# Chosen experts only in the last layer, earlier row normalisation in the projections, and a perceptron over three blocks

## The chip, the cores and the metric

One NeuronCore of a Trainium2 chip runs one program. The metric is the device time of one execution in microseconds; a kernel's time is the median of its runs. The core has TensorE (PE in the profile, with PEld for its weight loads), VectorE (DVE), ScalarE (ACT), GpSimd (POOL), SyncE (SP) and 16 DMA engines. They run at the same time and wait for each other through semaphores.

## The reference

Four layers are applied to `x`, 6250 rows of 256 float32, each on the row-normalised `x` and each added to `x`:

```python
x = x + _L0_gnn_ref(_layernorm(x), src, dst, ...)      # two graph attention layers, 4 heads of 64
x = x + _L0_ffn_ref(_layernorm(x)[None], ...)[0]       # attention chooses 2 of 4 experts with weights
x = x + _L1_gnn_ref(_layernorm(x), src, dst, edge_weight, ...)
x = x + _L1_ffn_ref(_layernorm(x)[None], ...)[0]
```

The third is the weighted-sum layer. It adds up the rows of the neighbours, times the weights of the edges, adds the row itself, and sends the result through a perceptron:

```python
h = jnp.maximum(aggr @ W1 + b1, 0.0) @ W2 + b2
h = jnp.maximum(h, 0.0)
...
return (h - mean) * scale * jax.lax.rsqrt(var) + offset
```

The fourth chooses for each row the 2 of 8 experts with the best scores, with no weights, though the reference computes all eight and masks:

```python
_, idx = jax.lax.top_k(gate_scores, K)                 # K = 2, E = 8
mask = jax.nn.one_hot(idx, E, dtype=x.dtype).sum(axis=-2)
h = jax.nn.gelu(jnp.einsum('td,edh->teh', xf, W1) + b1[None], approximate=False)
y = jnp.einsum('teh,ehd->ted', h, W2) + b2[None]       # D = 256, H = 512
out = jnp.einsum('ted,te->td', y, mf)
```

## The kernel before

`x` stays in SBUF as `pg.X`, 49 blocks (NB) of 128 rows (P). The program is a row of phases. `Program.phase` ends each with a barrier of all engines and clears its semaphores on GpSimd (lines 96 to 102), so no phase overlaps the next. In order: three sorts of edges (`sd_`, `sf_`, `ss_`); row statistics and projection `p1_`, attention `g1_`, its finish, projection `p2_`, attention `g2_`, its finish; statistics, projection `p3_`, attention `g3_`, experts `e1_` with 4 experts; statistics, table `p4_`, weighted sums `g4_`, perceptron `m4_`; statistics, projection `p5_`, choice of experts `w5_`, experts `e2_` with 8; and the store. Within a phase each engine has its own list of instructions, written by hand, and `wait_ge` on semaphores joins them. `rolled` writes out the first blocks of a loop and leaves the rest to a loop of the sequencer, two blocks a pass.

**Projection** (`project`, p1, p2, p3, p5; p4 has no matrix). For block j DVE normalises the rows (L719; p2 copies them, L648), PE transposes them in two halves (L869), ACT copies the transposes out of PSUM (L893), PE multiplies by the weights (L880), ACT copies the products (L898) and DVE splits four columns of them in three (L666 to L669) and keeps eight others (L648), or, in p5, adds the bias (L834). SP stores the rows (L786). PE and ACT already take the transposes of block j+1 ahead of the products of block j. DVE does block j's normalisation and then the last step of block j-1.

**Experts** (`experts`). Weights of all experts are loaded first (L1525 to L1528). For a group of seven blocks DVE normalises, PE transposes, ACT copies (L1558). Then for each expert PE makes the hidden layer, transposed, with the weights as the stationary operand (L1589, `up`), ACT applies Gelu with its bias (L1566), PE makes the output (L1602, `down`), DVE adds the bias (L1545) and adds the output times the gate to `x` (L1548). PE does `up(e)` and then `down(e - 1)`. Every expert is computed for every row.

**Weighted sums** (`weighted_sums`). POOL gathers 128 rows of the table by an indirect DMA per chunk (L1663), DVE makes a one-hot matrix (L1681), PE multiplies (L1718), and DVE adds the result to the block whose number it reads from memory into a register (L1689, L1693). SP has no work after the loads of records.

**Perceptron** (`isomorphism_mlp`). Per block: `enter` on DVE (L719, L1779), transposes (L1849), copy (L1830), first products (L1855), Relu on ACT (L1834), second products (L1861), `leave` on DVE (bias L1785, Relu L1787, statistics L1789). PE does all three of its steps for block j before block j+1. Afterwards a loop over the 49 blocks does four operations of 256 columns, each waiting for the one before (L1816, L1819, L1821, L1823).

## Time and profile before

| | us |
|---|---|
| median of 3 runs | 11781.88 |
| the three runs | 11776.23 to 11784.46 |
| the profiled execution, its own time | 11780.55 |
| its span | 11778.8 |

| engine | busy us | share |
|---|---|---|
| PE | 8844.3 | 75% |
| DVE | 7624.1 | 65% |
| POOL | 5028.8 | 43% |
| ACT | 3977.4 | 34% |

The profile is one execution. Its page gives the busy time of each engine, the span in 40 slices with the granted clock of TensorE in tenths of 2.4 GHz (0.5 is 1.2 GHz), and the costliest groups of instructions by line. The trace behind it can be asked for any stretch. As the phases don't overlap, the shares of the whole span say little about one of them; each has to be read in its own window.

### The profile page before, as it was taken

The page shows a single profiled execution, that of the slowest core. Times are in us where ns is not written, and L with a number is a line of the kernel's source. Part 1 is how long each engine was busy: PE and PEld are TensorE (multiplying, and loading weights), DVE is VectorE, ACT ScalarE, POOL GpSimd, SP SyncE. Part 2 cuts the span into 40 slices and gives each one's busy share as a digit, 9 for nine tenths or more (in the row PEclk, how much of TensorE's full clock was granted, in tenths as well). Part 3 has the DMA queues.
Part 4 walks back from the last instruction along what each step waited for, and adds up shares of the span by engine and source line. Part 5 has one row for each costly group of instructions (what it writes and reads, how often), then busy time and mean ns, then how long its engine had stood idle before and what let it go on. Part 6 is the DMA issues. An engine that isn't in the chain of part 4 may idle for free. (4 is left out here: it accounts for less than half of the span.)

```text
span 11778.8 us, 185090 instructions
## 1 busy us (share of the span) xinstructions
PE 8844.3 (75%) x51832; PEld 6455.5 (55%) x52376; DVE 7624.1 (65%) x18962; ACT 3977.4 (34%) x12347; POOL 5028.8 (43%) x4906
## 2 busy tenths in 40 slices
PE   4353189379998379998278998879957886389999
PEld 2222169267776257777257777656633334256666
DVE  7879599279998478998578888752245554522222
ACT  1506212156666156666133333322200001022221
POOL 0707426067775067776056666530017772000000
PEclk8575565589999589999578888779976657599999
DMA  0000000034346134336011112850013332010000
GB/s 27 2 6 2 8 1 3 23 94 101 100 100 82 43 90 100 100 100 88 24 14 12 12 12 12 11 23 0 0 47 105 105 105 45 0 33 0 0 0 22
DMA packets 277369, 486.03 MB, mean 41 GB/s; under 512 B 107706, under 2 KB 181279, under 8 KB 276384
## 3 DMA queue, kind: packets, MB, share of 16 engines
q0 software_dynamic: 199840, 405.52, 19.9%
q1 hardware_dynamic: 76672, 70.49, 1.8%
q8 instruction: 366, 6.00, 0.2%
q14 instruction: 491, 4.02, 0.1%
HBM read 438.40 MB, written 37.53 MB: 40 GB/s over the span
## 5 line engine op out<-in xcount | busy, mean ns | idle before, releaser
L1004 POOL DMA_INDIRECT g_g<-table_gat,g_node x1976 | 2016.5, 1021 | 812.7 <-issue 521.0
L1297 PE MATMUL g_p_o<-g_msg,g_ohf 128*128 128x260 f32 (+1 forms) x6520 | 1373.1, 351 | 218.3 <-issue 217.4
L1004 POOL DMA_INDIRECT g_g<-table_ffn,g_node x1284 | 1235.7, 962 | 649.4 <-DVE g_msg L1105 337.2
L1261 PE MATMUL g_p_mx<-g_elt,headsel 128*128 128x128 bf16 x13040 | 1397.7, 235 | 93.8 <-issue 48.3
L1261 PEld LDWEIGHTS g_p_mx<-g_elt,headsel 128*128 128x128 bf16 x13040 | 1026.0, 106 | 562.7 <-issue 227.1
L1663 POOL DMA_INDIRECT g_g<-table_gin,g_node x844 | 804.3, 953 | 1207.5 <-DVE g_lane L660 950.6
L1297 PEld LDWEIGHTS g_p_o<-g_msg,g_ohf 128*128 128x128 f32 x6520 | 1072.0, 200 | 336.9 <-issue 247.8
L1545 DVE TENSOR_TENSOR e_t<-e_pd,e_b2s 128x256 f32<-128x256 f32 x588 | 249.6, 424 | 1469.2 <-PE e_pd L1602 1469.2
L1039 DVE TENSOR_REDUCE g_tf<-g_p_mx 128x4 f32<-128x2048 f32 x494 | 1126.4, 2280 | 34.0 <-PE g_p_mx L1263 22.0
L1263 PE MATMUL g_p_mx<-negbig,g_noh 128*128 128x512 bf16 x2716 | 1133.1, 417 | 6.1 <-issue 6.1
L1589 PE MATMUL e_pu<-e_yt,e_w1s 128*128 128x448 f32 x2688 | 1051.1, 551 | 6.6 <-ACT e_yt L1558 6.6
L1602 PE MATMUL e_pd<-e_w2s,e_hid 128*128 128x256 f32 x4704 | 1026.7, 379 | 0.0
L1718 PE MATMUL g_p_o<-g_g,g_oh 128*128 128x256 f32 x1688 | 865.6, 626 | 214.5 <-issue 114.9
L1274 PEld LDWEIGHTS g_p_g<-g_tab,g_oht 128*128 128x128 f32 x6520 | 868.4, 199 | 259.0 <-DVE g_tab L1082 238.1
L1218 ACT ACTIVATE g_msg<-g_g,g_msg 128x64 f32<-128x64 f32 x3952 | 988.9, 332 | 8.1 <-DVE g_msg L1098 8.1
L1602 PEld LDWEIGHTS e_pd<-e_w2s,e_hid 128*128 128x128 f32 x4704 | 894.8, 190 | 142.9 <-issue 26.0
L1274 PE MATMUL g_p_g<-g_tab,g_oht 128*128 128x8 f32 x6520 | 835.4, 255 | 157.0 <-DVE g_tab L1082 156.9
L1188 ACT ACTIVATE g_oht<-g_p_t 128x512 f32<-128x512 bf16 x815 | 486.8, 597 | 1380.5 <-PE g_p_t L1251 1378.8
L1566 ACT ACTIVATE e_hid<-e_pu,e_b1s 128x448 f32<-128x448 f32 x672 | 425.6, 633 | 1285.2 <-PE e_pu L1589 1245.7
L1589 PEld LDWEIGHTS e_pu<-e_yt,e_w1s 128*128 128x128 f32 x2688 | 522.3, 195 | 503.9 <-issue 488.8
L1718 PEld LDWEIGHTS g_p_o<-g_g,g_oh 128*128 128x128 f32 x1688 | 391.4, 283 | 688.3 <-DVE g_oh L1681 539.5
L1039 DVE TENSOR_REDUCE g_tm<-g_p_mx 128x4 f32<-128x1024 f32 x642 | 753.0, 1214 | 13.8 <-PE g_p_mx L1263 12.8
(473 smaller groups left out, 14507.9 us busy)
## 6 DMA issues: line engine op xcount, KB each, us to landing
g_g<-table_gat,g_node POOLq DMA_INDIRECT x1976
g_g<-table_ffn,g_node POOLq DMA_INDIRECT x1284, 2.7
g_g<-table_gin,g_node POOLq DMA_INDIRECT x844, 2.7
table_gat<-p_tb SPq DMA_DIRECT2D x98, 135.0 KB, 1.9
hidden_rows<-h SPq DMA_DIRECT2D x7, 896.0 KB, 4.0
h_again<-hidden_rows SPq DMA_DIRECT2D x7, 896.0 KB, 10.9
table_gin<-p_y SPq DMA_DIRECT2D x49, 128.0 KB, 1.7
X<-in_x SPq DMA_DIRECT2D x1, 6144.0 KB
```

Of the source, the lines that this page charges most:

```text
L1004: eng.indirect_dma_start(out=gath[i % NG][:, t, :], out_offset=None, in_=table, in_offset=bass.IndirectOffsetOnAxis(ap=node[:, i, t:t + 1] ...
L1039: eng.tensor_reduce(out, p_mx[:, TP * half:TP * (half + 1), :, :].rearrange("p t h e -> p h t e"), AX.XY, ALU.max).then_inc(s_mr, 1)
L1188: eng.activation(oht[r % 4][:, :, :], p_t[:, :, 0:P], ACT.Copy, bias=1.0, scale=-1.0)
L1218: last = eng.activation(msg[r % 2][:, t, h, 0:dh], gath[r][:, t, h * dh:(h + 1) * dh], ACT.Copy, scale=msg[r % 2][:, t, h, dh:W])
L1261: eng.matmul(p_mx[:, t, h, :], pg.headsel[:, h, :], elt[r % 2][:, t, :], start=(h == 0), stop=False, skip_group_check=True)
L1263: last = eng.matmul(p_mx[:, t, :, :], noh[r % 4][:, t, :], pg.negbig[:, :, :], start=False, stop=True, skip_group_check=True)
L1274: x = eng.matmul(p_g[:, t, 0:2 * HEADS], oht[r % 4][:, t, :], tab[r % 2][:, :, :], start=True, stop=True)
L1297: x = eng.matmul(p_o[r % 2][:, 0:HEADS * W], ohf[r % 4][:, t, :], msg[r % 2][:, t, :, :], start=(t == 0), stop=(t == T - 1))
L1589: last = eng.matmul(pu[u % 4][:, 0:HALF], w1s[:, e, k, f * P:(f + 1) * P], yt[:, k, half * HALF:(half + 1) * HALF], start=(k == 0), stop=( ...
L1602: last = eng.matmul(pd[u % 2][:, 0:D], hid[e % 2][:, f, j * P:(j + 1) * P], w2s[:, e, f, :], start=(f == 0), stop=(f == FC - 1))
L1663: eng.indirect_dma_start(out=gath[c % NG][:, :], out_offset=None, in_=table, in_offset=bass.IndirectOffsetOnAxis(ap=node[:, c:c + 1], axis ...
L1718: eng.matmul(p_o[c % NO][:, 0:D], oh[c % NO][:, :], gath[c % NG][:, :], start=True, stop=True).then_inc(s_o, 1)
```

## The change

1. `chosen_experts` takes the place of `experts` for `e2_`. From the 0/1 choice it computes for each row the two places that the row has in a list sorted by expert, each expert's part padded to whole tiles of 128 rows: 2 x 49 + 8 = 106 tiles. DVE normalises the blocks and POOL scatters each twice by indirect DMAs into DRAM (`rows_in`). When all are there, SP loads the tiles one by one, up to six ahead; per tile PE transposes the rows, multiplies them by the up weights of the tile's expert (rows stationary, 512 columns moving), DVE adds the bias, ACT applies Gelu, PE transposes the hidden layer in four parts, ACT copies it, PE multiplies by the down weights, DVE adds the bias and SP stores the tile (`rows_out`). The expert's number is read into a register by DVE and PE (`owned`) twice per tile each. When all are stored, POOL gathers the two outputs of each row and DVE adds them to `x`. These loops are written out, not rolled.
2. `weighted_sums` also clears `rows_in`: one memset on POOL and 16 stores on SP.
3. In `project` with a matrix DVE normalises block j+1 ahead of the last step of block j-1.
4. In `isomorphism_mlp` DVE enters block j+1 and leaves block j-2, PE does the transposes of block j+1, the first products of j and the second of j-1, ACT likewise; of the finish only the normalisation stays a loop over blocks, the scale, the offset and the addition to `x` go over seven blocks per operation.

```diff
@@ -843,9 +843,15 @@
                 extend()
             post = attend if att is not None else keep if score is not None else None

+            if w is not None:
+                normalise(0, 0, 0)
+
             def body(j, r, g):

-                normalise(j, r, g)
+                if w is None:
+                    normalise(j, r, g)
+                elif not isinstance(j, int) or j + 1 < NB:
+                    normalise(j + 1, 1 - r, g + r)
                 if post is None:
                     return
                 if isinstance(j, int):
+def chosen_experts(pg, tag, E, w1, b1, w2, b2, sel, rows_in, rows_out):
...
+            for r in range(RING):
+                eng.wait_ge(s_sc[r], 32 * uses(NB, RING, r))
+
+            def store(t):
+                eng.wait_ge(s_ob, t + 1)
+                eng.dma_start(rows_out[t * P:(t + 1) * P, :], ob[t % RL][:, :]).then_inc(s_st[t % RL], 16)
+
+            for t in range(NX):
+                wait(eng, s_ty, t - RL + 1)
+                eng.dma_start(yin[t % RL][:, :], rows_in[t * P:(t + 1) * P, :]).then_inc(s_ld[t % RL], 16)
+                if t >= RL - 1:
+                    store(t - RL + 1)
+            for t in range(NX - RL + 1, NX):
+                store(t)
+            for r in range(RL):
+                eng.wait_ge(s_st[r], 16 * uses(NX, RL, r))
+
+        @block.gpsimd
+        def _(eng):
+            eng.iota(tid[:, :], pattern=[[1, NX]], base=0, channel_multiplier=0,
+                     allow_small_or_imprecise_dtypes=True).then_inc(s_io, 1)
+            eng.wait_ge(s_pos, 2)
+            for j in range(NB):
+                r = j % RING
+                eng.wait_ge(s_y, j + 1)
+                for k in range(2):
+                    eng.indirect_dma_start(out=rows_in, out_offset=bass.IndirectOffsetOnAxis(ap=place[:, j, k:k + 1], axis=0),
+                                           in_=y[r][:, :], in_offset=None, bounds_check=NX * P - 1,
+                                           oob_is_err=False).then_inc(s_sc[r], 16)
+            for r in range(RL):
+                eng.wait_ge(s_st[r], 16 * uses(NX, RL, r))
+            for i in range(2 * NB):
+                r = i % RING
+                wait(eng, s_x, i - RING + 1)
+                eng.indirect_dma_start(out=y[r][:, :], out_offset=None, in_=rows_out,
+                                       in_offset=bass.IndirectOffsetOnAxis(ap=place[:, i // 2, i % 2:i % 2 + 1], axis=0))\
+                    .then_inc(s_ga[r], 16)
+
+        @block.vector
+        def _(eng):
...
+            for j in range(NB):
+                r = j % RING
+                wait(eng, s_sc[r], 32 * (j // RING))
+                normalised(eng, pg, y[r][:, :], pg.X, j).then_inc(s_y, 1)
+            eng.wait_ge(s_own, 1)
+            eng.wait_ge(s_w, 64)
+
+            def owned(t):
+                return eng.value_load(owneri[0:1, t:t + 1], min_val=0, max_val=E - 1)
+
+            def hidden_bias(t):
+                e = owned(t)
+                eng.wait_ge(s_up, t + 1)
+                wait(eng, s_ge, t - 1)
+                eng.tensor_tensor(hb[t % 2][:, :], pu[t % 2][:, :], b1s[:, bass.ds(e, 1), :].rearrange("p o f -> p (o f)"),
+                                  ALU.add).then_inc(s_hb, 1)
+
+            def output_bias(t):
+                e = owned(t)
+                eng.wait_ge(s_dn, t + 1)
+                wait(eng, s_st[t % RL], 16 * (t // RL))
+                eng.tensor_tensor(ob[t % RL][:, :], pd[t % 2][:, 0:D], b2s[:, bass.ds(e, 1), :].rearrange("p o d -> p (o d)"),
+                                  ALU.add).then_inc(s_ob, 1)
+
+            for i in range(NX + 2):
+                if i < NX:
+                    hidden_bias(i)
+                if i >= 2:
+                    output_bias(i - 2)
+            for i in range(2 * NB):
+                r = i % RING
+                x = pg.X[:, i // 2, :]
+                eng.wait_ge(s_ga[r], 16 * (i // RING + 1))
+                wait(eng, s_x, i)
+                eng.tensor_tensor(x, x, y[r][:, :], ALU.add).then_inc(s_x, 1)
+            eng.wait_ge(s_x, 2 * NB)
+
+        @block.scalar
+        def _(eng):
+            def rows(t):
+                eng.wait_ge(s_ty, t + 1)
+                wait(eng, s_up, t - 1)
+                eng.activation(yt[t % 2][:, :, :], py[t % 2][:, 0:2, :], ACT.Copy).then_inc(s_yt, 1)
+
+            def hidden(t):
+                eng.wait_ge(s_th, t + 1)
+                wait(eng, s_dn, t - 1)
+                eng.activation(ht[t % 2][:, :, :], ph[t % 2][:, :, :], ACT.Copy).then_inc(s_ht, 1)
+
+            rows(0)
+            for i in range(NX + 1):
+                if i >= 1:
+                    hidden(i - 1)
+                if i + 1 < NX:
+                    rows(i + 1)
+                if i < NX:
+                    eng.wait_ge(s_hb, i + 1)
+                    wait(eng, s_th, i - 1)
+                    eng.activation(hid[i % 2][:, :], hb[i % 2][:, :], ACT.Gelu).then_inc(s_ge, 1)
+
+        @block.tensor
+        def _(eng):
+            v = sel[:, :, :].rearrange("p j e -> p (j e)")
+            eng.matmul(pu[0][:, 0:NB * E], pg.before[:, :], v, start=True, stop=True)
+            eng.matmul(pu[1][:, 0:NB * E], pg.ones[:, :], v, start=True, stop=True).then_inc(s_pp, 1)
+
+            def owned(t):
+                return eng.value_load(owneri[0:1, t:t + 1], min_val=0, max_val=E - 1)
+
+            def transpose_rows(t):
+                eng.wait_ge(s_ld[t % RL], 16 * (t // RL + 1))
+                wait(eng, s_yt, t - 1)
+                for k in range(2):
+                    last = eng.transpose(py[t % 2][:, k, :], yin[t % RL][:, k * P:(k + 1) * P], pg.ident[:, :])
+                last.then_inc(s_ty, 1)
+
+            def up(t):
+                e = owned(t)
+                eng.wait_ge(s_yt, t + 1)
+                wait(eng, s_hb, t - 1)
+                for k in range(2):
+                    last = eng.matmul(pu[t % 2][:, :], yt[t % 2][:, k, :],
+                                      w1s[:, bass.ds(e, 1), k, :].rearrange("p o f -> p (o f)"),
+                                      start=(k == 0), stop=(k == 1))
+                last.then_inc(s_up, 1)
+
+            def transpose_hidden(t):
+                eng.wait_ge(s_ge, t + 1)
+                wait(eng, s_ht, t - 1)
+                for f in range(FC):
+                    last = eng.transpose(ph[t % 2][:, f, :], hid[t % 2][:, f * P:(f + 1) * P], pg.ident[:, :])
+                last.then_inc(s_th, 1)
+
+            def down(t):
+                e = owned(t)
+                eng.wait_ge(s_ht, t + 1)
+                wait(eng, s_ob, t - 1)
+                for f in range(FC):
+                    last = eng.matmul(pd[t % 2][:, 0:D], ht[t % 2][:, f, :],
+                                      w2s[:, bass.ds(e, 1), f, :].rearrange("p o d -> p (o d)"),
+                                      start=(f == 0), stop=(f == FC - 1))
+                last.then_inc(s_dn, 1)
+
+            eng.wait_ge(s_w, 64)
+            eng.wait_ge(s_own, 1)
+            transpose_rows(0)
+            for i in range(NX + 2):
+                if i < NX:
+                    up(i)
+                if 1 <= i <= NX:
+                    transpose_hidden(i - 1)
+                if i + 1 < NX:
+                    transpose_rows(i + 1)
+                if i >= 2:
+                    down(i - 2)
+
+            eng.wait_ge(s_ze, 1)
+            parts = cleared.rearrange("(p r) d -> p (r d)", p=P)
+            for k in range(16):
+                eng.dma_start(parts[:, k * ZC:(k + 1) * ZC], zero[:, :]).then_inc(s_cl, 16)
+            eng.wait_ge(s_cl, 256)

         @block.gpsimd
         def _(eng):
+            eng.memset(zero[:, :], 0.0).then_inc(s_ze, 1)
             eng.wait_ge(s_dec, 1)
             for c in range(ncol):
                 wait(eng, s_o, c - NG + 1)
...

+            enter(0, 0, 0)
+
             def body(j, r, g):
-                enter(j, r, g)
-                if not (isinstance(j, int) and j == 0):
-                    leave(j - 1, 1 - r)
+                if not isinstance(j, int) or j + 1 < NB:
+                    enter(j + 1, 1 - r, g)
+                if not isinstance(j, int) or j >= 2:
+                    leave(j - 2, r)
             rolled(eng, NB, 2, body)
-            leave(NB - 1, (NB - 1) % 2)
+            for j in (NB - 2, NB - 1):
+                leave(j, j % 2)
             eng.wait_ge(s_bn, NB)
             c = Chain(eng, s_c)
             mean, rstd = pg.mean[:, :], pg.rstd[:, :]
@@ -1811,29 +2092,39 @@
             c.do(eng.reciprocal(rstd, rstd))
             with eng.Fori(0, NB) as j:
                 v = blk(acc, j)
-                x = blk(pg.X, j)
-                f = j * 3
                 eng.tensor_scalar(v, v, pg.mean[:, bass.ds(j, 1)], pg.rstd[:, bass.ds(j, 1)], ALU.subtract,
                                   ALU.mult).then_inc(s_f, 1)
-                eng.wait_ge(s_f, f + 1)
-                eng.tensor_tensor(v, v, rows[:, 1, :], ALU.mult).then_inc(s_f, 1)
-                eng.wait_ge(s_f, f + 2)
-                eng.tensor_tensor(v, v, rows[:, 2, :], ALU.add).then_inc(s_f, 1)
-                eng.wait_ge(s_f, f + 3)
-                eng.tensor_tensor(x, x, v, ALU.add)
+            G = 7
+            for q in range(NB // G):
+                v = acc[:, q * G:(q + 1) * G, :]
+                eng.wait_ge(s_f, NB)
+                eng.tensor_tensor(v, v, rows[:, 1:2, :].broadcast_to([P, G, D]), ALU.mult).then_inc(s_sc, 1)
+            for q in range(NB // G):
+                v = acc[:, q * G:(q + 1) * G, :]
+                eng.wait_ge(s_sc, q + 1)
+                eng.tensor_tensor(v, v, rows[:, 2:3, :].broadcast_to([P, G, D]), ALU.add).then_inc(s_of, 1)
+            for q in range(NB // G):
+                x = pg.X[:, q * G:(q + 1) * G, :]
+                eng.wait_ge(s_of, q + 1)
+                eng.tensor_tensor(x, x, acc[:, q * G:(q + 1) * G, :], ALU.add)

...
+            def inputs(j, r):
                 eng.wait_ge(s_tp, j + 1)
                 wait(eng, s_m1, j - 1)
                 eng.activation(at[:, r, :, :], pt[r][:, :, 0:P], ACT.Copy).then_inc(s_at, 1)
+
+            def body(j, r, g):
+                if not isinstance(j, int) or j + 1 < NB:
+                    inputs(j + 1, 1 - r)
                 eng.wait_ge(s_m1, j + 1)
                 wait(eng, s_m2, j - 1)
                 for f in range(2):
                     last = eng.activation(h1[:, r, f, :], p1[r][:, f, 0:P], ACT.Relu, bias=b1s[:, f:f + 1])
                 last.then_inc(s_h1, 1)
             eng.wait_ge(s_w, 112)
+            inputs(0, 0)
             rolled(eng, NB, 2, body)
             eng.wait_ge(s_va, 1)
             eng.activation(pg.rstd[:, :], pg.rstd[:, :], ACT.Sqrt).then_inc(s_sq, 1)
@@ -1842,12 +2133,23 @@
         def _(eng):
             eng.wait_ge(s_w, 112)

-            def body(j, r, g):
+            def transposes(j, r):
                 eng.wait_ge(s_a, j + 1)
                 wait(eng, s_at, j - 1)
                 for k in range(2):
                     last = eng.transpose(pt[r][:, k, 0:P], a[:, r, k * P:(k + 1) * P], pg.ident[:, :])
                 last.then_inc(s_tp, 1)
+
+            def second(j, r):
+                eng.wait_ge(s_h1, j + 1)
+                wait(eng, s_b2, j - 1)
+                for k in range(2):
+                    last = eng.matmul(p2[r][:, 0:D], h1[:, r, k, :], w2s[:, k, :], start=(k == 0), stop=(k == 1))
+                last.then_inc(s_m2, 1)
+
+            def body(j, r, g):
+                if not isinstance(j, int) or j + 1 < NB:
+                    transposes(j + 1, 1 - r)
                 eng.wait_ge(s_at, j + 1)
                 wait(eng, s_h1, j - 1)
                 for f in range(2):
@@ -1855,12 +2157,11 @@
                         last = eng.matmul(p1[r][:, f, 0:P], w1s[:, k, f * P:(f + 1) * P], at[:, r, k, :],
                                           start=(k == 0), stop=(k == 1))
                 last.then_inc(s_m1, 1)
-                eng.wait_ge(s_h1, j + 1)
-                wait(eng, s_b2, j - 1)
-                for k in range(2):
-                    last = eng.matmul(p2[r][:, 0:D], h1[:, r, k, :], w2s[:, k, :], start=(k == 0), stop=(k == 1))
-                last.then_inc(s_m2, 1)
-            rolled(eng, NB, 2, body)
+                if not isinstance(j, int) or j >= 1:
+                    second(j - 1, 1 - r)
+            transposes(0, 0)
+            rolled(eng, NB, 2, body, lead=2)
+            second(NB - 1, (NB - 1) % 2)

...
-            weighted_sums(pg, "g4_", NCOL, table, rec["src"], bmap["src"], acc)
+            weighted_sums(pg, "g4_", NCOL, table, rec["src"], bmap["src"], acc, rows_in)
...
-            experts(pg, "e2_", 8, ins["L1_ffn_W1"], ins["L1_ffn_b1"], ins["L1_ffn_W2"], ins["L1_ffn_b2"], gate)
+            chosen_experts(pg, "e2_", 8, ins["L1_ffn_W1"], ins["L1_ffn_b1"], ins["L1_ffn_W2"], ins["L1_ffn_b2"], gate,
+                           rows_in, rows_out)
```

## Rows read from the trace of the kernel before

**Rows 1.** The page: the span; TensorE's granted clock in 40 slices, tenths.
```profile
span 11778.8 us, 185090 instructions
...
PEclk8575565589999589999578888779976657599999
```

**Rows 2.** Busy time by window: p1, p2, p3, g4, m4 loop, m4 finish, p5, e2.
```profile
core 0: us, PE busy (x) PEld busy (x) DVE busy (x) ACT busy (x) POOL busy (x), PEclk, DMA share, GB/s
2115.80:2371.20 255.40, 122.74 (x294) 73.35 (x294) 64.60 (x305) 37.89 (x98) 0.00 (x0) 0.51 0.08 29
3911.50:4158.70 247.20, 121.59 (x294) 72.75 (x294) 58.80 (x305) 37.89 (x98) 0.00 (x0) 0.51 0.09 30
5743.30:5933.30 190.00, 68.00 (x294) 61.00 (x294) 62.43 (x305) 28.10 (x98) 0.00 (x0) 0.50 0.03 4
...
8848.00:9848.90 1000.90, 809.22 (x1571) 365.56 (x1570) 540.80 (x1569) 0.00 (x0) 746.00 (x783) 0.61 0.38 103
9848.90:10041.50 192.60, 123.54 (x674) 94.72 (x674) 95.80 (x241) 48.48 (x145) 0.00 (x0) 0.95 0.02 5
10049.20:10145.70 96.50, 0.00 (x0) 0.00 (x0) 82.75 (x196) 0.00 (x0) 0.00 (x0) 0.50 0.00 0
10174.60:10292.10 117.50, 66.15 (x294) 61.07 (x294) 28.10 (x98) 18.77 (x49) 0.00 (x0) 0.50 0.00 0
...
10305.90:11755.00 1449.10, 1392.28 (x5026) 956.57 (x5026) 375.35 (x833) 320.07 (x511) 0.00 (x0) 0.97 0.02 7
```

**Rows 3.** The chain that ended last, in order of time: start us, us, engine, line.
```profile
10343.05 26.79 PE e_pu L1589 x64
10369.85 12.09 PE e_pd L1602 x56
10381.93 12.03 PE e_pu L1589 x32
```

**Rows 4.** Groups of instructions by line: count, busy us, mean ns, idle before.
```profile
L1188 ACT ACTIVATE g_oht<-g_p_t 128x512 f32<-128x512 bf16 x815 | 486.8, 597 | 1380.5 <-PE g_p_t L1251 1378.8 <-issue 1.7
L1566 ACT ACT_TABLE_LOAD x14 | 18.0, 1283 | 0.2
...
L1545 DVE TENSOR_TENSOR e_t<-e_pd,e_b2s 128x256 f32<-128x256 f32 x392 | 166.4, 424 | 969.6 <-PE e_pd L1602 969.6
```

**Rows 5.** Groups of POOL: gathers of 1 KB rows and scatters of records.
```profile
L1663 POOL DMA_INDIRECT g_g<-table_gin,g_node x844 | 804.3, 953 | 1207.5 <-DVE g_lane L660 950.6 <-issue 187.7 <-PE g_p_o L1718 69.2
L592 POOL DMA_INDIRECT records_ffn<-sf_code,sf_dest x289 | 366.5, 1268 | 97.3 <-issue 82.9 <-POOL sf_code L586 14.4
```

**Rows 6.** DMA issues of the page: KB each, us from issue to landing.
```profile
table_gat<-p_tb SPq DMA_DIRECT2D x98, 135.0 KB, 1.9
```

**Rows 7.** Timeline of one block of the perceptron: PE's 128- and 256-column matmuls.
```profile
9941.00 1.16 PE L1855 MATMUL m_p<-m_at,m_w1s 128*128 128x128 f32 x8 [0.47 <-ACT m_at L1830]
9942.87 1.13 PE L1861 MATMUL m_p<-m_w2s,m_h 128*128 128x256 f32 x4 [0.71 <-ACT m_h L1834]
```

**Rows 8.** One line of the aggregation: DVE's register load, ns min/median/max.
```profile
L1689 DVEq TENSOR_LOAD <-g_bmap x844: 297/302/326, 8770.9 to 9845.9; - x169
L1689 DVEq FUSED_REGOPS  x844: 190/190/190, 8771.3 to 9846.2; - x169
```

**Rows 9.** Timeline of one block of p1 (start us, us, engine, line).
```profile
2250.90 0.41 DVE L719 TENSOR_SCALAR p_y<-X,mean,rstd 128x256 f32 x1 [0.57 <-DVE erp L648]
...
2251.85 2.02 PE L880 MATMUL p_pf<-p_wt,p_yt 128*128 128x272 f32 x4
...
2253.91 0.39 ACT L898 ACTIVATE p_tb<-p_pf 128x264 f32<-128x264 f32 x1 [1.43 <-PE p_pf L880]
...
2255.36 0.17 DVE L648 TENSOR_SCALAR erp<-p_pf 128x8 f32 x1 [0.16 <-DVE p_tb L669]
2255.81 0.41 DVE L719 TENSOR_SCALAR p_y<-X,mean,rstd 128x256 f32 x1 [0.28 <-DVE erp L648]
```

**Rows 10.** A group of the attention's finish: DVE over 1792 columns.
```profile
L1354 DVE TENSOR_TENSOR f_z<-f_z,f_br 128x1792 f32<-128x1792 f32 x7 | 14.2, 2024 | 0.2
```

109 lines of the change are left out of this document (106 added, 3 removed).

## The prediction, made before the change was run

> **What bounds the kernel now.** I read the page's slices of the granted clock first (near full in the experts and attention, half in the short stages) [rows 1], then busy time by stage [rows 2]. The program is a row of phases with barriers between them, so each stage counts by itself and its time is its window. The largest window that the change touches is the last layer of experts, 1449.1 us with PE busy 1392 and the clock at 0.97 [rows 2]. Its chain alternates 32 up matmuls in 12.03 us and 56 down matmuls in 12.09 us [rows 3]: PE is the only limit, and all eight experts are computed for every block. The other touched windows are bound by a round trip through engines: p1, p2, p3 and p5 take 255.4, 247.2, 190.0 and 117.5 us at a clock of 0.50, that is 1.2 GHz, with PE busy less than two thirds; the perceptron's loop takes 192.6 us with PE 123.5 and DVE 95.8, and its finish 96.5 us of DVE alone [rows 2].
>
> **The last expert layer.** Removed: 1449.1 us. Added, in series, because each part waits for the whole of the one before:
> (a) Places. Some 20 small DVE operations on 392 to 848 columns. The 256-column addition is 0.42 us [rows 4], so about 0.5 us each and 10 us; with the barrier 12. The weight loads no longer hold up the start, since the scatters below hide them.
> (b) Scatter: 49 x 2 = 98 indirect DMAs on POOL. The nearest rows are the scatters of the sort, mean 1.27 us, with an idle time of 0.3 us between them (82.9 us over 289); the gathers of 1 KB rows are 0.95 us plus 0.3 [rows 5]. Bounds 98 x 1.25 = 123 and 98 x 1.6 = 157; I take 147, nearer to the scatter row, since these too write DRAM. SP loads nothing before all have landed: 3 us, then 3 for the first load of 128 KB (135 KB lands in 1.9 us [rows 6]) and the first transposes.
> (c) 106 tiles (98 + 8). One float32 product is two matmuls, as the counts show (56 for 7 blocks of 4 chunks). Up: 4 matmuls of 512 columns; 448 take 12.03 / 32 = 0.376, so 0.43 each and 1.72 us. Down: 8 of 256 columns at 12.09 / 56 = 0.216, 1.73 us [rows 3]. Six transposes of 128 columns: eight matmuls of that width take 1.16 us including the last one's latency [rows 7], 0.12 apart, 0.72 us. PE sum 4.17 us a tile. ACT has two copies and a Gelu: 0.60 us for 512 columns [rows 4], 0.6 + 0.4 + 0.6 = 1.6. DVE has a 512- and a 256-column addition, 0.85 + 0.42 at most. Both hide. SP moves 256 KB a tile, 60 GB/s, where the aggregation moves 103 GB/s at a DMA share of 0.38 [rows 2]; a load is queued behind the store of five tiles earlier, and still leaves two tiles ahead of its use. PE's order puts other groups between a group and the answer it needs, 2 to 4 us against round trips of 1.6 to 2, so it should not wait.
> New on PE are two register loads per tile. On DVE one is 0.30 us plus 0.19 of register work [rows 8]. They sit in the sequencer, behind which six or eight matmuls should be queued. Lower bound nothing (a gain is excluded, nothing is removed), upper bound 2 x 0.49 = 1.0 us a tile, 104 us in all; I take 0.13. So 4.3 us, 106 x 4.3 = 456 us, plus 5 to drain and store the last tile.
> (d) Gather: 98 x 1.25 = 123 us by the gather row [rows 5], then 4 for the last landing and addition; the additions to X hide.
> Sum: 12 + 147 + 6 + 456 + 5 + 123 + 4 = 753, which is 696 less.
> By the Trainium skill (DMA: Bandwidth & Descriptors, "Latency and other measured facts") a register load from memory has a floor of about 0.6 us, which is an estimate of 2 x 106 x 0.6 = 127 us if all were exposed; the row of this trace has 0.30, and the sum goes by the row.
> ScalarE's tables: Copy behind Gelu could need a load of 1.283 us each way. In this trace the loads stand once per pass of a loop (14 for 672 Gelus, [rows 4]), and the new stage is unrolled, so I count none; with two per tile ACT would need 4.2 us, about PE's own time, so the price is under 50 us.
>
> **Clearing rows in the aggregation.** 14 MB of stores on SP (now idle there) and a memset on POOL ahead of the first gather, where POOL waits anyway (950.6 us of its idle time until the first lane list [rows 5]). DMA is used to 0.38 and 16 gathers are in flight. Nothing; at worst 20 us if the gathers slow while the 14 MB pass.
>
> **Projections.** DVE now normalises block j+1 before it finishes block j-1, so the transposes of the next block no longer wait for the end of the one before. p1 now, one block from 2250.90 to 2255.81: normalise 0.41, matmuls start at 2251.85 and take 2.02, copy 0.39 from 2253.91, split and keep to 2255.53, 0.28 to the next, 4.91 us [rows 9]. After it this round serves two blocks, 2.5 us each at 1.2 GHz. PE then would be busy 0.48 + 1.81 = 2.3 of 2.5 us, so I expect the clock to go to 2.4 GHz as in the stages that are that busy; then DVE binds: normalise 0.41, split 1.23, gaps of 0.3 to 0.5, 2.1 us. I take 2.2: 49 x 2.7 = 133 each for p1 and p2. For p3 (now (190 - 12) / 49 = 3.63) 2.1 us: 74. For p5 (now (117.5 - 6) / 49 = 2.27; new limits are DVE about 1.0 and PE at 1.2 GHz 1.3) 1.2: 52. Together 392; at 1.2 GHz throughout 345.
>
> **Perceptron.** Now 3.74 us a block at a clock of 0.95. DVE is busy 95.8 / 49 = 1.96 us for five operations [rows 2]; with five gaps of 0.1 it is 2.5. PE needs 8 x 0.11 + 4 x 0.216 + 2 x 0.11 = 2.0 [rows 7]. With three blocks under way DVE binds: 49 x (3.74 - 2.5) = 61. Finish: 196 operations in 96.5 us become 49 of 0.42 plus loop work (between 0.42 and 0.70 a pass, I take 0.55, 27 us) and 21 of 1792 columns at 2.02 us [rows 10], 42: 69, so 27 less. Together 88.
>
> **The sum** against the profiled execution: 696 + 392 + 88 = 1176 less. Its span is 11778.8 us and its own time 11780.55, 1.3 below the median of 11781.88. 11780.6 - 1176 = 10604.6; with the 1 us to the median, 10606.
>
> **Rivals.** (1) Register loads exposed on PE. For: PE has none today, so no row shows its queue running past one. Against: the loads of the trace run beside the instruction in front of them. Price up to 104 - 14 = 90 us: 10695. (2) The projections stay at 1.2 GHz. For: all four are at 0.50 now. Against: the perceptron has 0.95 with PE issuing barely half of the time. Price 47: 10653. (3) The tile loop runs at a mixed clock, as the aggregation, which shows 0.61 while PE waits between small groups [rows 2]. For: four groups with waits a tile. Against: PE has no wait of length. Each dense group begins slowly after the transposes (64 matmuls in 26.79 us where 2 x 12.03 is the usual [rows 3]), so the clock does answer to short pauses. Price 4.17 / 0.61 - 4.3 = 2.5 us a tile, 268 us: 10875.
> The Trainium skill (TensorE: Matmul & The Clock Gate, "A second HAM failure mode: psum-queue depth-cycling") describes this third case, a clock that swings because PE idles briefly between groups; the perceptron's 0.95 speaks against it.
> (4) Slower than before: the scatters and gathers of whole rows through DRAM wait for each transfer to land instead of being issued at 1.25 to 1.6 us. It decides from 1176 / 196 = 6.0 us more each, some 7.5; the rows show 0.95 and 1.27 with eight and more in flight [rows 5], so this would need something that the trace has nowhere. At 9 us: 12040. (5) The change does not do what it says: the tiles are not fewer. 106 fixed tiles stand in the code against 392 block-expert pairs, so this is excluded. (6) All small terms fall well: scatters at 1.25, projections at their limits: 10550.
>
> **Chances.** Forecast with its small spreads 0.60; (1) 0.14; (2) 0.12; (3) 0.06; (4) 0.01; (6) 0.07. The range takes in the forecast, (1), (2) and (6): 10490 to 10740. A difference under 0.2%, about 24 us, could not be told from no change here; 1176 us is fifty times that, so faster 0.985, same 0.005, slower 0.01.
>
> **What would show it.** PE's matmuls in the tile loop 4.3 us a tile with idle time near nothing and a clock above 0.9; the first transposes of rows some 165 us behind the start of the stage; POOL busy on both sides of the tile loop and idle in it; no table loads in it; p1 and p2 about 120 us long with a clock well above 0.5; the perceptron's DVE idle on PE near nothing. Wrong would make it: PE idle by "issue" in the tile loop (register loads), a clock near 0.6, scatters above 1.6 us apart.

## The result and the profile after

| | before | after |
|---|---|---|
| median, us | 11783.17 of 4 runs | 10563.46 of 4 runs |
| lowest and highest | 11776.23 to 11797.35 | 10560.53 to 10565.22 |
| profiled execution, its own time | 11780.55 | 10565.22 |
| its span | 11778.8 | 10563.3 |

The ratio of the times is 0.8963, with a 95% interval from 0.8948 to 0.8979. The forecast was 10606, in a range from 10490 to 10740.

The page of the changed kernel: the span and the granted clock in 40 slices, as in [rows 1].

```profile
span 10563.3 us, 179416 instructions
...
PEclk8566565589999979999967888887799765567697
```

The same windows as in [rows 2], in the changed kernel: p1, p2, p3, the perceptron's loop, its finish, p5, and the whole of e2.

```profile
core 0: us, PE busy (x) PEld busy (x) DVE busy (x) ACT busy (x) POOL busy (x), PEclk, DMA share, GB/s
2116.90:2236.50 119.60, 72.04 (x294) 44.83 (x294) 62.62 (x305) 37.72 (x98) 0.00 (x0) 0.93 0.18 61
3776.80:3891.60 114.80, 69.82 (x294) 43.47 (x294) 56.73 (x305) 36.71 (x98) 0.00 (x0) 0.93 0.19 64
5477.90:5585.30 107.40, 67.92 (x294) 61.05 (x294) 60.33 (x305) 28.18 (x98) 0.00 (x0) 0.50 0.05 7
9514.00:9634.50 120.50, 106.21 (x674) 86.07 (x675) 92.05 (x237) 48.76 (x145) 0.00 (x0) 0.98 0.00 0
9635.00:9706.00 71.00, 2.04 (x10) 1.28 (x8) 65.01 (x87) 0.87 (x3) 0.00 (x0) 0.53 0.00 0
9736.60:9803.00 66.40, 61.76 (x294) 59.20 (x294) 28.12 (x98) 18.82 (x49) 0.00 (x0) 0.50 0.00 0
9816.80:10537.90 721.10, 442.90 (x1912) 308.85 (x1912) 190.83 (x380) 148.94 (x319) 189.73 (x197) 0.80 0.29 91
```

All touched stages fell except g4, which only has the clearing added. From the end of one phase to the end of the next, in the two traces (us):

| stage | before | after | less | forecast |
|---|---|---|---|---|
| p1 | 255.1 | 119.9 | 135 | 133 |
| p2 | 246.5 | 115.0 | 132 | 133 |
| p3 | 189.8 | 107.7 | 82 | 74 |
| g4, with the clearing | 1100.1 | 1099.9 | 0 | 0 |
| m4 | 296.0 | 201.5 | 95 | 88 |
| p5 | 117.3 | 66.8 | 51 | 52 |
| e2 | 1449.2 | 721.1 | 728 | 696 |

These add up to 1222; the untouched stages are 7 us longer in all, each by less than 3, so the profiled executions differ by 1215.3. The forecast was 1176.

Inside e2, the windows of the places, the scatters, the first tile, the tiles and the gathers:

```profile
core 0: us, PE busy (x) PEld busy (x) DVE busy (x) ACT busy (x) POOL busy (x), PEclk, DMA share, GB/s
9817.30:9829.00 11.70, 2.86 (x4) 1.05 (x4) 8.68 (x20) 0.00 (x0) 0.11 (x1) 0.50 0.93 325
9831.00:9956.00 125.00, 0.00 (x0) 0.00 (x0) 20.16 (x46) 0.00 (x0) 95.33 (x98) 0.50 0.43 157
9960.00:9972.00 12.00, 9.67 (x19) 4.32 (x20) 1.38 (x2) 4.00 (x7) 0.00 (x0) 0.58 0.16 49
9972.00:10399.00 427.00, 427.00 (x1876) 300.82 (x1875) 116.09 (x208) 144.64 (x313) 0.00 (x0) 1.00 0.21 63
10405.00:10538.00 133.00, 0.00 (x0) 0.00 (x0) 41.70 (x98) 0.00 (x0) 93.42 (x98) 0.51 0.33 97
```

In the fourth line PE is busy for all of the 427 us at a clock of 1.00: the tiles are bound by PE alone. In the second and the last POOL sets the pace with its indirect DMAs: DVE, which normalises or adds, waits for them, and PE and ACT have nothing to do.

Groups of e2 by line, columns as in [rows 4]:

```profile
L1843 PE MATMUL e_pu<-e_w1s,e_yt 128*128 x424 | 203.1, 602 | 2.0 <-ACT e_yt L1804 2.0
L1721 POOL DMA_INDIRECT expert_rows_in<-e_y,e_place x98 | 96.1, 980 | 43.3 <-issue 28.0 <-DVE e_y L719 15.2
L1729 POOL DMA_INDIRECT e_y<-expert_rows_out,e_place x98 | 93.4, 953 | 478.3 <-DMA expert_rows_out<-e_ob 448.8 <-issue 28.7 <-DVE X L1796 0.9
```

A tile by the timeline (start us, us, engine, line):

```profile
10199.49 0.38 PE L1835 MATMUL e_py<-ident,e_yin 128*128 128x128 f32 x2
...
10199.71 1.89 PE L1860 MATMUL e_pd<-e_w2s,e_ht 128*128 x8
...
10201.44 1.88 PE L1843 MATMUL e_pu<-e_w1s,e_yt 128*128 x4
...
10203.15 0.60 PE L1852 MATMUL e_ph<-ident,e_hid 128*128 128x128 f32 x4
...
10203.59 0.38 PE L1835 MATMUL e_py<-ident,e_yin 128*128 128x128 f32 x2
```

From one pair of transposes to the next it is 4.10 us, and no group shows an idle time ahead of it.

The register loads of PE's two sequencers are in the trace of one line (count, ns min/median/max, first and last start):

```profile
L1829 PEldq TENSOR_LOAD <-e_owneri x212: 295/301/494, 9960.4 to 10399.0; - x106
L1829 PEldq FUSED_REGOPS  x212: 151/151/171, 9961.0 to 10399.3; - x106
```

Each tile has two, of 0.30 us with 0.15 of register work and a check behind it. With the small gaps between them that is 0.59 us of the sequencer's time for each. In the 427 us none of it shows as a gap on PE.

### The profile page after: what moved, and what is told of

Same layout as the page of the kernel before. It is cut to its first block and busy times, and to the rows that moved or that the text cites. A ratio compares the mean times of both kernels' runs of the same rounds, so it can differ in the third digit from the quotient of the medians.

```text
span 10563.3 us, 179416 instructions
## 1 busy us (share of the span) xinstructions
PE 7798.2 (74%) x48718; PEld 5752.3 (54%) x49262; DVE 7411.1 (70%) x18383; ACT 3807.1 (36%) x12155; POOL 5226.8 (49%) x5104
## 5 line engine op out<-in xcount | busy, mean ns | idle before, releaser
L1968 DVE TENSOR_TENSOR acc_gin<-acc_gin,g_p_o 128x256 f32 x844 | 355.5, 421 | 495.1 <-PE g_p_o L1993 481.7
L1033 DVE TENSOR_TENSOR g_noh<-count,g_lane 128x512 bf16<-128x512 f32 x815 | 563.7, 693 | 3.9 <-issue 3.5
L1097 DVE TENSOR_TENSOR g_z<-g_p_g,g_g 128x32 f32<-128x32 f32 x815 | 156.2, 192 | 580.5 <-PE g_p_g L1280 579.5
L1123 DVE SCALAR_TENSOR_TENSOR acc<-acc,g_corr,g_p_o 128x65 f32 x1976 | 542.5, 277 | 25.4 <-PE g_p_o L1303 21.5
L1202 ACT ACTIVATE g_ohf<-g_noh 128x512 f32<-128x512 bf16 x815 | 499.3, 613 | 0.7 <-issue 0.3
L567 PE MATMUL ss_p_w<-ss_valw,ss_ohpf 128*128 128x68 f32 x1664 | 449.4, 421 | 23.2 <-ACT ss_ohpf L495 23.2
```

Source lines behind the costliest of these rows:

```text
L1033: eng.tensor_tensor(noh[r % 4][:, :, :], pg.count[:, :].unsqueeze(1).broadcast_to([P, T, P]), lo.unsqueeze(2).broadcast_to([P, T, P]), ALU ...
L1123: last = eng.scalar_tensor_tensor(out=a, in0=a, scalar=corr[r % 4][:, h:h + 1], in1=p_o[r % 2][:, h * W:(h + 1) * W], op0=ALU.mult, op1=AL ...
L1202: eng.activation(ohf[r % 4][:, :, :], noh[r % 4][:, :, :], ACT.Copy, bias=1.0, scale=-1.0)\
```

## The experiments

### Each part alone

x1, x2, x3, x7, x8 and x11 were executed four times each, x4, x5, x6, x9 and x10 once. The four executions of the changed kernel lie within 5 us.

The kernel before with one part of the change: (x1) the last expert layer and the clearing of its rows, (x2) the order in the projections, (x3) the perceptron. The core of x2's edit, in `project`:

```diff
+            if w is not None:
+                normalise(0, 0, 0)
...
-                normalise(j, r, g)
+                if w is None:
+                    normalise(j, r, g)
+                elif not isinstance(j, int) or j + 1 < NB:
+                    normalise(j + 1, 1 - r, g + r)
```

> The kernel before with the expert part of the change alone (chosen experts and the clearing of their rows). Theory (the parts add up, since barriers part the stages): the last stage goes from 1449 to 721 us and nothing else moves, so 728 us less than the kernel before, about 11055 us. Rival (the clearing slows the aggregation, or the parts lean on each other): the aggregation's 1100 us grow by 20 us or more, or the sum of the three parts alone misses the whole, 1220 us, by more than 25 us.

> The kernel before with the earlier normalisation in the projections alone. Theory: p1, p2, p3 and p5 become 120, 115, 108 and 67 us as in the changed kernel, 400 us less, about 11383 us. Rival (part of that gain comes from what the other parts leave behind, such as the clock of TensorE at a stage's start): p1 and p2, which run ahead of everything else that changed, gain the same 267 us, but p5 stays above 80 us.

> The kernel before with the perceptron's part alone. Theory: the stage goes from 296 to 202 us, about 95 us less, 11688 us, and DVE is the one that limits the loop at 2.4 to 2.5 us a block. Rival (PE limits, since it takes three steps of different blocks in turn): the loop stays above 2.8 us a block and the stage above 215 us.

| | us | ratio, 95% interval | stages |
|---|---|---|---|
| x1 | 11064.48 | 0.9381 [0.9365, 0.9397] | e2 719.7, g4 1102.1 |
| x2 | 11390.37 | 0.9660 [0.9644, 0.9676] | p1 119.2, p2 113.8, p3 107.5, p5 67.3 |
| x3 | 11695.21 | 0.9921 [0.9904, 0.9937] | m4 201.9 |

Against the 11789.01 of these runs the parts save 724.5, 398.6 and 93.8 us, 1217 together, where the whole saves 1219.7. So the parts don't touch each other, and each stage that a part shortens has in its own kernel the length that it has in the whole, within 1.5 us. x1 also shows that the clearing costs nothing: its g4 is 2 us longer than in the kernel before, but x2 and x3, which clear nothing, have 1102.1 and 1102.3 too. In x2 p5 took 67.3 us and not more than 80, so its rival falls. x3's stage took 201.9 us and not more than 215, so its rival falls too.

### What keeps the fourth projection at 1.2 GHz (x4)

In the changed kernel p5 has PE busy 61.76 of 66.4 us, and the clock stays at 0.50. p1 and p2 have PE busy less of their time and get 0.93. The products of p1 are 272 columns wide, those of p5 only 8. x4 is the changed kernel with p5's weights widened by 120 columns of zeros, so that each product moves 128:

```diff
+WIDE = 128
...
+    if score is not None:
+        cols = WIDE
...
+                eng.memset(wt[:, :, width:cols], 0.0).then_inc(s_wx, 1)
```

> The changed kernel, with the products of p5 widened from 8 to 128 columns (the 120 new ones are zeros that nobody reads). In the changed kernel p5 takes 66.5 us at a clock of 0.50 with PE busy 61.8 us, while p1 with products of 272 columns got 0.93. Theory (the granted clock follows the width of what streams through the array and not the busy share): with 128 columns the clock rises above 0.8, PE falls well below 60 us, and p5 becomes DVE's, 50 to 58 us, although PE does more. Rival (the stage is too short, or its waits keep the clock down): the clock stays at 0.50 and p5 stays at 66 us or grows by a few us.

The kernel took 10551.92 us, and p5 56.0 instead of 66.8. Its window, and a group of its products there, then the same group of the changed kernel:

```profile
9736.60:9787.00 50.40, 38.44 (x273) 33.17 (x274) 23.34 (x91) 17.58 (x46) 0.00 (x0) 0.94 0.00 0
...
L891 PE MATMUL p_pf<-p_wt,p_yt 128*128 128x128 f32 x196 | 32.7, 291 | 0.1
```

```profile
L886 PE MATMUL p_pf<-p_wt,p_yt 128*128 128x8 f32 x196 | 42.4, 328 | 0.0
```

Sixteen times the columns, and each product ends sooner, because the clock is 0.94 instead of 0.50. PE is then busy for 76% of the window, against 93%. Apart from the memset of the zeros ahead of the loop only the width of the products differs between the two, and with it the clock went from one level to the other some 8 us into the stage. The expectation also said that p5 would become DVE's. That isn't shown: DVE is busy less than half of the window and waits 0.68 us for PE's products once in two blocks.

### The same for the third projection (x10)

p3's products are 32 columns wide and its clock is 0.50 as well. Its weights were widened to 128 columns in the same way:

```diff
+    wide = 128 if width == 16 else cols
...
-                    last = eng.matmul(pf[r][:, 0:cols], yt[:, r, k, :], wt[:, k, :], start=(k == 0), stop=(k == 1))
+                    last = eng.matmul(pf[r][:, 0:wide], yt[:, r, k, :], wt[:, k, :], start=(k == 0), stop=(k == 1))
```

> The changed kernel with the third projection's products widened from 32 to 128 columns (96 columns of zeros that nobody reads). In the changed kernel this stage takes 107.7 us at a granted clock of 0.50. Theory A: DVE's chain of 2.0 to 2.1 us a block binds. Then the clock rises above 0.8 as it did with the fourth projection's wide products, and the stage stays at 107.7 within 4 us; the kernel within 10 us of 10563. Theory B: PE's round trip at 1.2 GHz binds. Then the stage falls below 100 us, and the kernel below 10555.

The kernel took 10563.90 us, the stage 109.7. The stage in four stretches:

```profile
5473.30:5500.00 26.70, 13.04 (x65) 10.45 (x66) 13.93 (x73) 6.14 (x21) 0.00 (x0) 0.69 0.05 7
5500.00:5530.00 30.00, 20.43 (x89) 16.20 (x87) 17.13 (x86) 8.44 (x29) 0.00 (x0) 0.61 0.05 7
5530.00:5560.00 30.00, 20.82 (x86) 16.82 (x87) 16.85 (x86) 8.25 (x29) 0.00 (x0) 0.56 0.05 8
5560.00:5583.20 23.20, 14.68 (x58) 11.75 (x56) 11.99 (x63) 5.37 (x19) 0.00 (x0) 0.50 0.05 8
```

Both theories missed something. Theory A's clock is wrong: it is 0.69 at the start, a mean of stretches at both levels, and 0.50 at the end, not above 0.8. Its time is right, 109.7 within the 4 us: the stretch at 0.61 has 86 DVE operations in 30 us and the one at 0.56 also 86, so the pace doesn't follow the clock, and theory B falls. DVE's part of a block, read from the changed kernel's p3 (the first rows are one block, the last starts the third):

```profile
5519.77 0.41 DVE L719 TENSOR_SCALAR p_y<-X,mean,rstd 128x256 f32 x1 [0.73 <-DVE erp_ffn L648]
5520.10 0.16 DVE L666 CAST p_tb<-p_tb 128x4 bf16<-128x4 f32 x1
...
5521.00 0.17 DVE L648 TENSOR_SCALAR erp_ffn<-p_pf 128x8 f32 x1
...
5521.45 0.41 DVE L719 TENSOR_SCALAR p_y<-X,mean,rstd 128x256 f32 x1 [0.28 <-DVE erp_ffn L648]
...
5523.87 0.41 DVE L719 TENSOR_SCALAR p_y<-X,mean,rstd 128x256 f32 x1 [0.73 <-DVE erp_ffn L648]
```

Two blocks take 4.10 us, and the idle time of DVE ahead of a normalisation, 0.73 and 0.28, is put down to its own operation before. DVE's own list of six operations a block binds, with the gaps in it; a faster PE doesn't shorten it. Why the clock sank during the stage stays open, and so does why the same width gave p5 0.94 and p3 not.

### How many register loads PE's sequencer hides (x5, x6)

The changed kernel with one and with three further loads behind each of the two of a tile, so four and eight per tile on PE; they load the same number, and nobody uses it.

```diff
+                for _ in range(1):        # three in x6
+                    eng.value_load(owneri[0:1, t:t + 1], min_val=0, max_val=E - 1)
```

> The changed kernel with each of PE's two register loads per tile doubled (the extra value isn't used). In the changed kernel the tiles are 4.10 us apart with PE never idle in them. A load with its register work takes PE's sequencer 0.59 us there. Theory (the sequencer runs ahead of the matmuls and has spare time): tiles stay within 4.1 to 4.3 us and the kernel within 20 us of 10563. Rival (the loads just fit, so any more is exposed): 2 x 0.59 = 1.2 us a tile more, 125 us, about 10690.

> The changed kernel with four times PE's register loads, six more per tile. Theory (the sequencer has 1 to 2 us a tile to spare, then binds): 6 x 0.59 = 3.5 us more work for it, of which 1.5 to 2.5 us a tile show, so 160 to 270 us more, 10720 to 10830. Rival (each load is hidden behind the matmuls queued in front of it, however many): under 50 us more. Rival (all exposed): 375 us more, 10940.

x5 took 10563.37 us, e2 720.9: two more loads per tile cost nothing. x6 took 10805.74 us, e2 971.4, which is 250 more, 2.3 us a tile, inside the band of its theory. PE in one tile of x6, and its groups in e2:

```profile
10199.72 1.99 PE L1862 MATMUL e_pd<-e_w2s,e_ht 128*128 x8 [0.61 <-ACT e_ht L1809]
10202.92 1.98 PE L1845 MATMUL e_pu<-e_w1s,e_yt 128*128 x4 [1.22 <-issue]
...
10206.13 0.48 PE L1862 MATMUL e_pd<-e_w2s,e_ht 128*128 x1 [0.57 <-ACT e_ht L1809]
```

```profile
L1845 PE MATMUL e_pu<-e_w1s,e_yt 128*128 x424 | 212.2, 623 | 132.9 <-issue 132.3 <-ACT e_yt L1804 0.6
```

The tile is 6.41 us long, and what stands ahead of the up products is "issue": the matmuls wait for nothing but the sequencer. The 0.6 us ahead of the down products are put down to ACT's copy of the hidden layer. In x6 the loads of a group of four start 0.65 us apart, so eight of them are some 5.2 us of sequencer time in a tile (an estimate from this trace), more than the 4.10 that PE's work takes. So the mechanism of rival 1 exists, and lies above four loads per tile; the two of the change are below it. A tile with six was not run.

The Trainium skill (DMA: Bandwidth & Descriptors, "Latency and other measured facts") has a floor of about 0.6 us for such a load. Here the load itself is 0.30 us, and 0.59 us pass from its start to the end of its check. With two per tile neither price counts, since both lie beside matmuls.

### Why a scatter took 0.98 us and not 1.27 (x9)

The prediction priced a scatter by the sort's, 1268 ns [rows 5]. The changed kernel shows 980. In x9 DVE does, behind each normalisation of the scatter stretch, two operations of the sort's kind:

```diff
+                for _ in range(2):
+                    c.do(eng.tensor_tensor(busy[:, :, :], pg.count16[:, :].unsqueeze(1).broadcast_to([P, 8, P]),
+                                           pg.count16[:, 0:8].unsqueeze(2).broadcast_to([P, 8, P]), ALU.is_equal))
```

> In the changed kernel's last expert stage a scatter of rows takes 0.98 us on POOL, where the sort's scatters take 1.27 us. Here two f16 operations of 128 x 1024 on DVE, of the kind that the sort runs beside its scatters, are added behind each of the 49 normalisations of the scatter stretch; they compute nothing that is used. Theory A: the sort's scatters are slower because DVE is busy beside them. Then the mean of the 98 scatters rises to 1.15 to 1.35 us, and the stage grows by 15 to 30 us. Theory B: the price belongs to the form of the transfer (short records, many columns of codes). Then the mean stays at 0.95 to 1.02 us. DVE's own chain, 2 x 1.2 + 0.45 = about 2.9 us a block against 2.56 of two scatters, can lengthen the stage by up to 17 us in either case, so the mean duration of one scatter decides and not the time: A 10580 to 10595, B 10563 to 10582.

The kernel took 10573.61 us, e2 734.4, 13.3 more. The scatters by line in x9 (ns min/median/max), then the same of the changed kernel:

```profile
L1722 POOL DMA_INDIRECT expert_rows_in<-e_y,e_place x98: 979/1068/1213, 9826.2 to 9964.0; - x98
```

```profile
L1721 POOL DMA_INDIRECT expert_rows_in<-e_y,e_place x98: 979/979/1022, 9831.1 to 9955.8; - x98
```

The mean in x9 is 1095 ns, which is in neither band: above the 1.02 of theory B, below the 1.15 of theory A. The added f16 work of DVE does lengthen POOL's indirect DMAs, by 0.115 us each, 11 of the 13 us. That is 40% of the 0.288 between 980 and 1268.

The trace of the kernel before settles whether the rest lies in the form of the transfer. These are the same scatters of the same sort, first while DVE is busy 379 of 399 us (mean 1338 ns), then in 63 us in which no other engine has any work (mean 973 ns):

```profile
L592 POOL DMA_INDIRECT records_ffn<-sf_code,sf_dest x234: 971/1464/1744, 891.6 to 1289.9; - x117
L592 POOL DMA_INDIRECT records_ffn<-sf_code,sf_dest x49: 971/972/992, 1299.8 to 1362.9; - x49
```

With the same records the sort's scatter takes 0.97 us once nothing runs beside it, so theory B falls: all of the 0.29 us came from the work beside the scatters. x9's two operations bring back 0.115 of it. Which of the sort's other operations, or of the other engines, bring the rest was not tried. And not all work of DVE does it: beside the tiles of x11's last layer, where DVE adds and normalises in f32, 69 scatters took 977 to 981 ns, while its gathers took from 947 to 1090 ns.

### Taking the scatters and gathers off the path (x7, x8, x11)

In the changed kernel PE stands idle for 125 us while POOL scatters and for 123 while it gathers. x7 splits the blocks of e2 in two parts, 25 and 24, each with its own rows in DRAM and its own 8 spare tiles. The second part's scatters go beside the tiles of the first, the first part's gathers beside those of the second:

```diff
+    PARTS = ((0, 25), (25, NB))
+    TP = [2 * (hi - lo) + E for lo, hi in PARTS]
...
-                eng.wait_ge(s_sc[r], 32 * uses(NB, RING, r))
+                eng.wait_ge(s_sc[r], 32 * uses(PARTS[0][1], RING, r))
...
+                if t == TA:
+                    for r in range(RING):
+                        eng.wait_ge(s_sc[r], 32 * uses(NB, RING, r))
```

x8 also gives the first expert layer, which until then computed all four experts for every row, the whole scheme in two parts, with the gate's weight multiplied in behind the gather. It has the wide products of x4 too, and the rows are cleared in the third attention. x11 is x8 with three parts:

```diff
-    PARTS = ((0, 25), (25, NB))
+    PARTS = ((0, 12), (12, 37), (37, NB))
```

> The changed kernel with the last layer cut into two halves of the blocks (25 and 24), each with its own sorted tiles (58 + 56 = 114 instead of 106) and its own tensors in DRAM: the scatters of the second half run beside the tiles of the first, the gathers of the first half beside the tiles of the second. In the changed kernel the stage has 721 us: 12 for the places, 128 of scatters, 435 of tiles and 130 to gather, one after the other. Theory (PE's tiles are the bound and POOL's transfers hide beside them): 12 + 64 + 5 + 114 x 4.10 = 467 + 5 + 66 = 619 us, 102 less, kernel 10461. Rival (DMA traffic or the extra work of DVE slows the tiles by 0.5 us and more): the tiles take over 525 us and the stage 680 or more.

> The same halves in both layers of experts: the layer with 4 experts and weights gets the scheme too (54 + 52 = 106 tiles; the weight is applied in the addition to x, and the clearing of rows moves to the third attention), and p5 has products of 128 columns, of which 120 are zeros. Theory: the first experts' stage goes from 760 to 12 + 64 + 5 + 435 + 5 + 66 = 587 us plus some 8 us for the choice as a phase and the weights, 165 less; p5 11 less; with the 102 of the last layer 10563 - 278 = 10285. Rival (the clearing disturbs the attention, where POOL's gathers and DVE are busy): the third attention's 1939 us grow by 20 or more.

> The version with both expert layers in two parts, 10296 us, with three parts of 12, 25 and 12 blocks instead of 25 and 24: only the first 12 blocks' scatters stand ahead of the tiles and only the last 12 blocks' gathers behind them, for 8 more tiles in each layer. Theory A: a part costs 8 tiles x 4.10 = 33 us and takes away 26 scatters ahead (26 x 1.28 = 33) and 24 gathers behind (24 x 1.25 = 30): the last expert stage goes from 624.6 to about 594 us, the first from 593.9 to about 560, the kernel to about 10230 (10200 to 10255). Theory B: DVE, with up to two additions and 1.5 normalisations per tile beside the products' additions, or a scatter that lands late, holds the tiles up: the tiles are more than 4.3 us apart and nothing is gained, 10280 or more.

| | us | ratio, 95% interval | e2 | e1 |
|---|---|---|---|---|
| changed kernel | 10563.46 | 0.8963 [0.8948, 0.8979] | 721.1 | 761.8 |
| x7 | 10466.5 | 0.8880 [0.8865, 0.8895] | 624.8 | 759.5 |
| x8 | 10296.42 | 0.8739 [0.8724, 0.8753] | 624.6 | 593.9 |
| x11 | 10214.58 | 0.8667 [0.8653, 0.8682] | 592.8 | 545.8 |

x7 was expected at 619 us for e2 and 10461 in all, and has 624.8 and 10466.5, so its rival (680 or more) falls. x8 was expected at 10285 and has 10296; its third attention is 1941.3 us long where the changed kernel has 1939.2, so the clearing doesn't disturb it.

Windows of x11's last expert stage; the second to the fourth are tiles:

```profile
9595.50:9655.00 59.50, 15.81 (x43) 7.96 (x44) 25.45 (x84) 5.46 (x10) 29.89 (x31) 0.57 0.74 271
9655.00:9800.00 145.00, 145.00 (x639) 102.09 (x638) 51.73 (x104) 48.88 (x106) 74.43 (x77) 1.00 0.42 135
9800.00:9950.00 150.00, 150.00 (x658) 105.74 (x658) 48.86 (x98) 51.29 (x111) 15.16 (x16) 1.00 0.26 79
9950.00:10130.00 180.00, 180.00 (x792) 126.94 (x791) 64.11 (x128) 61.22 (x132) 48.34 (x48) 1.00 0.33 100
10130.00:10188.30 58.30, 16.02 (x72) 11.53 (x70) 18.64 (x43) 4.50 (x9) 24.89 (x26) 0.68 0.24 74
```

PE is busy for all of 475 us at full clock while POOL scatters and gathers beside it, so x11's theory B falls. Its theory A holds for e2 (592.8 against about 594). For e1 it said 560, and 545.8 came: it charged 8 more tiles where a part adds only one tile per expert, 4 x 4.10 = 16 us, and 593.9 + 16 - 63 = 547. x11 is faster than both kernels, 349 us below the changed one.

## Why the prediction held, step by step

**The bound of e2.** PE was the only limit of the layer before, and fewer tiles are what moved it: 728 us less against 696. The parts, in order:

| part of e2 | forecast | measured | read from |
|---|---|---|---|
| places, barrier | 12 | 14.3 | stage start 9816.8 to the first scatter, 9831.1 |
| 98 scatters | 147 | 125.7 | to the end of the last, 9956.8 |
| landing, first load | 6 | 3.6 | to the first transposes, 9960.4 |
| 106 tiles | 456 | 442 | to the end of the last products, 10402.3 |
| drain | 5 | 3.2 | to the first gather, 10405.5 |
| 98 gathers | 123 | 123.0 | to the end of the last, 10528.5 |
| last landing, addition, end | 4 | 9.4 | to the end of the stage, 10537.9 |

**Mis-sized: the scatters.** Term (b) took 1.5 us from the sort's row; its lower bound, 123, from the gathers, was near the true price, 98 x (0.98 + 0.30) = 125. The step chose the row by what the operation does (it writes DRAM). The mean of that row, 1.27 us, holds the work that ran beside it, which e2 lacks: the sort's own scatters take 0.97 us where nothing runs beside them, and x9 brings a part of the difference back. The landing and first load came in 3.6 us, where 3 + 3 was taken.

**Mis-sized: the tiles.** The step put PE's sum at 4.17 us a tile and added 0.13 for register loads. The trace has 4.10 and no gap: the transposes take 0.11 each, not 0.12, and the loads nothing (x5 has room for two more). The step's upper bound for a load, 0.49 us, added durations only; with the gaps of the sequencer it is 0.59. 106 x 4.10 = 435 leaves some 7 us for the start at 1.2 GHz, which the forecast had nowhere. It is the third of the windows of e2 above, 12 us at a clock of 0.58.

**Too small: the end of e2.** The last addition ends at 10530.8, and the stage closes 7.1 us later; before, the last operation ended at 11754.6 and the stage at 11755.0. The barrier waits for POOL there, by the line of its DRAIN in that stretch (ns min/median/max, start):

```profile
L96 POOLq DRAIN  x1: 17042/17042/17042, 10520.7 to 10520.7; - x1
```

It ends at 10537.7, 9.2 us behind POOL's last gather, and the other engines pass the barrier at 10537.9. In the kernel before POOL has nothing to do in this stage. x7, x9 and x11 show the same, a DRAIN of 17.0 us that ends 6.4 to 7.0 us behind the last addition. So this stage, which ends with POOL's gathers, pays some 7 us at its barrier, which the forecast had nowhere. Why the DRAIN lasts so long stays open.

**Copy, Gelu and tables; the clearing.** No price was counted for either, and none came: ScalarE loaded a table once in e2, and g4 is as long as before, with 16 stores of 848 KB in it. POOL's wait for the first lane list did cover the memset.

**Projections.** The step that DVE's order was what PE waited for held in all four. p1 and p2 took 2.14 and 2.04 us a block (2.2 forecast) and went to a clock of 0.93, as the step said. p3's pace was 2.05 (2.1 forecast) with 7 us around it, not 12. In p5 the forecast 1.2 us a block is the 1.27 of the trace, near the 1.3 that the step gave PE at 1.2 GHz, and not DVE's 1.0. x4 then comes to the other limit in length, though not by DVE: at a clock of 1.00 two blocks take 2.10 us. The step "PE then would be busy 2.3 of 2.5 us, so I expect the clock to go to 2.4 GHz" is where the reason was weaker than the outcome: it gave the right clock for p1 and p2, but by the same reason p5, with PE busy 93%, should have had it, and it stayed at 0.50. The clock of p1 and p2 was in part luck.

**Perceptron.** 2.48 us a block (2.5 forecast) in the loop, bound by DVE, which waits for PE 10.3 us in all:

```profile
9569.88 0.48 DVE L2056 SCALAR_TENSOR_TENSOR m_a<-m_y,m_e,acc_gin 128x256 f32<-128x256 f32 x1
...
9572.04 0.48 DVE L2056 SCALAR_TENSOR_TENSOR m_a<-m_y,m_e,acc_gin 128x256 f32<-128x256 f32 x1
...
9572.78 0.42 DVE L2062 TENSOR_TENSOR acc_gin<-m_p,m_rows 128x256 f32 x1 [0.25 <-PE m_p L2147]
...
9574.84 0.48 DVE L2056 SCALAR_TENSOR_TENSOR m_a<-m_y,m_e,acc_gin 128x256 f32<-128x256 f32 x1
```

The finish, groups by line; the three of 1792 columns are as long as [rows 10]:

```profile
L2095 DVE TENSOR_SCALAR acc_gin<-acc_gin,mean,rstd x49 | 20.2, 412 | 4.7 <-DVE rstd L2092 0.4
L2101 DVE TENSOR_TENSOR acc_gin<-acc_gin,m_rows 128x1792 f32<-128x1792 f32 x7 | 13.6, 2019 | 0.0
```

A pass of the normalisation takes 0.41 and 0.1 of idle time, 25 us in all, where 27 were taken. The loop gave back 63 us and the finish 31, where 61 and 27 were forecast.

**The rivals.** (1) Register loads exposed: x5 says no for two and for four loads, x6 yes for eight. (2) Projections at 1.2 GHz: true of p3 and p5, not of p1 and p2. For p3 it was no loss, since DVE binds (x10), so the price of 47 us was too high for it; for p5 it costs 10.8 us (x4). (3) A mixed clock in the tile loop: 1.00 in 427 us. The failure that the Trainium skill describes (TensorE: Matmul & The Clock Gate, "A second HAM failure mode: psum-queue depth-cycling") is therefore not in this loop, in which PE has no idle time between its groups; the trace can't show what it would have done with some. (4) Transfers that are waited for one by one: 1.28 us from one scatter to the next and 1.25 from one gather to the next, while a scatter lands in 2.4 us and a gather in 2.7, so they overlap. (The prediction's 12040 for 9 us each is some 60 us low by its own terms: 10606 + 98 x 7.5 + 98 x 7.75 = 12100.) (5) Fewer tiles: PE has 1912 matmuls in e2 instead of 5026. (6) All small terms well, 10550: the result, 10563, is nearer to this case than to the forecast's 10606, because the scatters fell to its bound. Of the 39 us between the two sums, e2 makes 32 (scatters 21, tiles 14, landing and drain 4, places and end -7), the projections 7 and the perceptron 7; the untouched stages take 7 back.
